# One two-row broadcast over 128 partitions for the digits of a pair of picked columns

## What was changed

The loop over the two digits goes away: one DMA reads both rows and writes both to every partition. The digit tiles, the one-hot tiles and the buffers that the digits borrow have 128 partitions in place of 125, ScalarE works on 128, and the semaphore counts 16 for a pair in place of 32. TensorE still reads 125 of the 128 partitions.

```diff
-        self.digit = m.sb("digit", [NP, ring, 2, PAIR * P]) if digit is None else digit
+        self.digit = m.sb("digit", [P, ring, 2, PAIR * P]) if digit is None else digit
...
-        self.hot = m.sb("hot", [NP, ring, BLOCKS + 1, PAIR * P], F32R)
+        self.hot = m.sb("hot", [P, ring, BLOCKS + 1, PAIR * P], F32R)
...
-        for d in range(2):
-            row = self.spots[d:d + 1, at, :].rearrange("d c e -> d (c e)")
-            sp.dma_start(self.digit[:, k, d, :], row.to_broadcast([NP, PAIR * P])).then_inc(self.digit_in[k], 16)
+        both = self.spots[0:2, at, :].rearrange("(o d) c e -> o d (c e)", o=1)
+        sp.dma_start(self.digit[:, k, :, :], both.to_broadcast([P, 2, PAIR * P])).then_inc(self.digit_in[k], 16)
...
-            wait(act, self.digit_in[j], (i * len(range(j, len(self.units), ring)) + v // ring + 1) * 32)
+            wait(act, self.digit_in[j], (i * len(range(j, len(self.units), ring)) + v // ring + 1) * 16)
...
-                           bias=self.marks.own[0:NP, q:q + 1]).then_inc(self.apart, 1)
+                           bias=self.marks.own[:, q:q + 1]).then_inc(self.apart, 1)
...
-        pe.matmul(out, self.hot[:, k, BLOCKS, edges],
+        pe.matmul(out, self.hot[0:NP, k, BLOCKS, edges],
...
-        digit = g.pen[0:NP, 0:4 * unit].rearrange("p (r d n) -> p r d n", r=2, d=2)
+        digit = g.pen[:, 0:4 * unit].rearrange("p (r d n) -> p r d n", r=2, d=2)
...
-        g.rooted = m.sb("rooted", [NP, NJ, D])
+        g.rooted_all = m.sb("rooted", [P, NJ, D])
+        g.rooted = g.rooted_all[0:NP]
```

More of the change, by code:

```diff
@@ L282, in pick_piece @@
             for s in range(2):
-                ins = pe.matmul(out, self.hot[:, k, q, edges],
+                ins = pe.matmul(out, self.hot[0:NP, k, q, edges],
                                 self.table[:, q, s, of.start * LOW:of.stop * LOW], start=False,
@@ L1056, in gcn_edges @@
         unit = PAIR * P
-        digit = g.pen[0:NP, 0:4 * unit].rearrange("p (r d n) -> p r d n", r=2, d=2)
-        early_digit = g.pen[0:NP, 4 * unit:6 * unit].rearrange("p (r d n) -> p r d n", r=1, d=2)
+        digit = g.pen[:, 0:4 * unit].rearrange("p (r d n) -> p r d n", r=2, d=2)
+        early_digit = g.pen[:, 4 * unit:6 * unit].rearrange("p (r d n) -> p r d n", r=1, d=2)
         work, cum = (g.pen[0:NP, n:n + NJ] for n in (6 * unit, 7 * unit))
@@ L1640, in mlp_edges @@
         marks = Marks(nc, stack, "mlp", D // 2)
-        digit = g.rooted[:, :, :].rearrange("p j f -> p (j f)")[:, 0:8 * PAIR * P].rearrange(
+        digit = g.rooted_all[:, :, :].rearrange("p j f -> p (j f)")[:, 0:8 * PAIR * P].rearrange(
             "p (r d n) -> p r d n", r=4, d=2)
```

## What the kernel has to compute

```python
x = _layernorm(x + gcn(x, src, dst))        # sum over edges of scaled, encoded rows h0[src]
x = _layernorm(x + spline(x, src, dst))     # sum over edges of basis-weighted rows
x = _layernorm(x + attention(x, src, dst))  # softmax over the edges of a node, rows x[src]
x = _layernorm(x + edge_mlp(x, src, dst))   # max over the edges of a node of an MLP of x[src], x[dst], edge_attr
```

## The kernel as it stood

| | us |
|---|---|
| median of three runs (14,870.3 to 14,877.77) | 14,873.62 |
| profiled execution: its time / its span | 14,857.52 / 14,855.8 |
| busy: PE / DVE / ACT / POOL | 8,801 / 8,907 / 6,180 / 10,837 |
| gcn, 530 to 3,400: POOL gathers, busy + idle ahead of them | 2,169.9 + 693.2 |
| attention, 7,750 to 10,960: POOL gathers | 2,284.3 + 855.8 |
| mlp, 11,250 to 14,680: POOL gathers | 2,579.2 + 830.6 |
| digit broadcasts of attention / gcn (with its early ones) / mlp | x750 / x550 + x300 / x400, 125 KB each |

### Profiler output for the unedited kernel

How to read it: one execution, slowest core, us unless ns; L and a number is a source line. 1 busy time by engine, 2 the same in 40 slices (tenths; PEclk the granted TensorE clock), 3 DMA queues, 4 the chain that set the end, 5 groups by cost and what they waited for, 6 DMA issues and landing times. The chain is left out here.

```text
span 14855.8 us, 198836 instructions
## 1 busy us (share of the span) xinstructions
PE 8801.4 (59%) x50824; PEld 8427.1 (57%) x50824; DVE 8907.4 (60%) x29478; ACT 6180.4 (42%) x16229; POOL 10837.1 (73%) x11336
## 2 busy tenths in 40 slices
PE   8799999993000000000018888888855888888884
PEld 7799999992000000000018888888844888888784
DVE  8666666664676667666655555555543555555554
ACT  1345454553444444444424334433322444444442
POOL 5777777775777777777767777777757777777776
PEclk6788899895555555555559999999977988889897
DMA  1233333333444444444423333333322222332231
GB/s 39 55 70 72 71 71 71 71 72 97 130 130 129 130 130 130 130 129 130 130 68 78 75 78 76 77 74 78 74 48 60 71 75 71 76 75 72 74 75 41
DMA packets 836435, 1262.82 MB, mean 85 GB/s; under 512 B 224274, under 2 KB 617718, under 8 KB 835343
## 3 DMA queue, kind: packets, MB, share of 16 engines
q0 software_dynamic: 411888, 596.93, 21.8%
q1 hardware_dynamic: 424214, 662.77, 13.6%
HBM read 969.49 MB, written 289.38 MB: 85 GB/s over the span
## 5 line engine op out<-in xcount | busy, mean ns | idle before, releaser
L176 POOL DMA_INDIRECT spln_rows<-spline_rows,spln_idx x3125 | 2990.1, 957 | 1020.1 <-issue 951.2
L176 POOL DMA_INDIRECT edge_mlp_ends<-node_rows,edge_mlp_idx x2725 | 2579.2, 947 | 830.6 <-issue 830.6
L176 POOL DMA_INDIRECT attn_rows<-att_rows,attn_idx x2375 | 2284.3, 962 | 855.8 <-issue 692.1
L283 PE MATMUL attn_out_ps<-attn_pick_table,attn_pick_hot 125*128 125x400 f32 (+1 forms) x12000 | 2691.6, 368 | 0.0
L176 POOL DMA_INDIRECT gcn_rows<-node_rows,gcn_idx x2275 | 2169.9, 954 | 693.2 <-issue 693.2
L283 PEld LDWEIGHTS attn_out_ps<-attn_pick_table,attn_pick_hot 125*128 125x128 f32 x12000 | 2337.9, 197 | 106.8
L648 PE MATMUL carry_ps<-g_ident,g_tail 128*32 128x128 f32 (+1 forms) x4 | 1.5, 382 | 3988.7 <-PEq L1312 3976.4
L648 PEld LDWEIGHTS carry_ps<-g_ident,g_tail 128*32 128x32 f32 (+1 forms) x4 | 0.5, 117 | 3989.7 <-issue 3989.7
L283 PE MATMUL gcn_out_ps<-gcn_pick_table,gcn_pick_hot 125*128 125x400 f32 x8800 | 1920.6, 363 | 0.0
L283 PEld LDWEIGHTS gcn_out_ps<-gcn_pick_table,gcn_pick_hot 125*128 125x128 f32 x8800 | 1750.4, 203 | 3.0
L252 ACT ACTIVATE attn_pick_hot<-attn_pick_digit,attn_marks_own 125x256 fp32r<-125x256 f32 x1875 | 786.7, 495 | 1924.8 <-DMA attn_pick_digit<-digit_rows 1738.3
(11 more groups left out here) (359 smaller groups left out, 18442.6 us busy)
## 6 DMA issues: line engine op xcount, KB each, us to landing
attn_pick_digit<-digit_rows SPq DMA_DIRECT2D x750, 125.0 KB
g_pen<-digit_rows SPq DMA_DIRECT2D x550, 125.0 KB
run<-attn_running SPq DMA_DIRECT2D x125, 425.0 KB, 3.1
run<-gcn_running SPq DMA_DIRECT2D x125, 400.0 KB, 2.6
spln_rows<-spline_rows,spln_idx POOLq DMA_INDIRECT x3125, 2.8
run<-spln_running SPq DMA_DIRECT2D x125, 400.0 KB
fill_rows<-attn_zero_slot SPq DMA_DIRECT2D x125, 400.0 KB, 9.0
g_rooted<-digit_rows SPq DMA_DIRECT2D x400, 125.0 KB
```

What stands on the lines that cost most here:

```text
L176: pool.indirect_dma_start(rows[:, b, t, :], None, table, bass.IndirectOffsetOnAxis(ap=idx[:, b, t:t + 1], axis=0)).then_inc(gathered[b], 16)
L283: ins = pe.matmul(out, self.hot[:, k, q, edges], self.table[:, q, s, of.start * LOW:of.stop * LOW], start=False, stop=(q, s) == (BLOCKS - ...
```

## A guess before measuring

Attention's digit loop (25.7 us a slot) loses about 2.2 us until GpSimd's 23.7 us binds: at most 250 us, counted as 180 us after start, tail and uneven slots. Forecast 14,690 us, range 14,630 to 14,800.

## Timing with the edit

The edit saved 0.89% of the run time.

The changed kernel takes 14,739.24 us (median of four runs, 14,733.89 to 14,749.37) against 14,871.96 us of the kernel before beside it: a ratio of 0.9911, 95% interval 0.9894 to 0.9928, 133 us less. The profiled execution has a span of 14,736.6 us, 119 us under the span before.

What follows compares the result with a forecast made beforehand.

Steps and rivals of the forecast that it cites:

- Only attention moves: Gcn and mlp, almost filled by GpSimd's gathers, should gain little; attention has some 250 us of 3,210 us open.
- The loop through the digits sets the slot: In attention, digit load, squares, Exp and scan form a loop of 25.7 us a slot; ScalarE waits 1,718 us for digits.
- Five engines before: A 125-partition digit broadcast seems to run on five DMA engines, at a share of 0.33 and 93 GB/s.
- the two digit rows and not the partitions would be spread: Rival: digit rows spread on two engines, 6.7 us a pair, 4 us more a slot, about 15,370 us; slower 0.04.
- One issue less as a gain: In attention's digit loop, one DMA issue less per pair counts among the 2.2 us won, for some 0.4 us.
- 2.2 us off the loop: In attention, faster digit transfer and one issue less take about 2.2 us off the loop of 25.7 us.
- the faster transfer: A pair's digits in attention's loop take 0.9 us for 256 KB, in place of 2.7 us for 250 KB.
- The 300 GB/s: Rate assumed for the 128-partition digit broadcast, some 300 GB/s; 128-partition transfers reach 343 GB/s at share 0.96.
- GpSimd's 23.7 us binds: In attention, GpSimd's gathers and issue time, 2,957 us over 125 slots, then set the slot at 23.7 us.
- the 250 us: The most attention can win before GpSimd binds: 2.0 us a slot, 250 us.
- The size of the gain: In attention, 1.45 us a slot counted as won, 180 us in all.
- lump allowance for start, tail and uneven slots: In attention, lowers the counted gain from at most 2.0 us to 1.45 us a slot, 250 to 180 us.

## Review

### Why the prediction was right, and which steps failed

The main cause of the measured 133 us is the step from 125 to 128 partitions. It spreads a digit broadcast over all sixteen DMA engines in place of five, and in attention that lets the first pair of digits land earlier in the loop of scan, digits, squares, Exp and next scan. With the 128 partitions alone and two broadcasts as before the kernel took 14,709.9 us against 14,890.8 us (181 us less); with the merging alone, over 125 partitions, 14,919.5 us against 14,889.1 us (30 us more). On the chip where the 128 partitions alone took 14,709.9 us the change as made took 14,753.0 us: the merging gave back 43 us.

- **Only attention moves: right.** From first to last gather gcn kept 2,862 and 2,861 us, mlp 3,409 and 3,409 us; attention up to its last Exp went from 3,229 to 3,099 us.
- **The loop through the digits sets the slot: right.** The slot went from 25.67 to 24.60 us, and of its three steps only the one in which the digits land shrank by more than 0.1 us, from 7.61 to 6.62 us. With the old broadcasts kept and only issued a slot earlier the kernel took 14,666.5 us, less than the change.
- **Five engines before: right.** The queue of the digits held 32.8% of the sixteen engines for 324 packets in 3 us; after the change it moved 304 packets in 1 us at 93.6%, at 49 ns a packet both times. That the two digit rows and not the partitions would be spread, for some 15,370 us, didn't come true.
- **One issue less as a gain: wrong.** The prediction counted the dropped issue among the 2.2 us won, for some 0.4 us. Two broadcasts over 128 partitions bring the first squares 6.28 us after the store's issue, the merged one 6.68 us, on one chip: 0.40 us lost in place of won. Why is not settled; the runs only show that merging also costs at 125 partitions, where the second pair came late as well.
- **2.2 us off the loop: mis-sized.** It came to 1.07 us a slot. The term that failed is the faster transfer, put at 1.8 us (from 2.7 us for 250 KB to 0.9 us for 256 KB, at some 300 GB/s): with the 128 partitions alone the first squares come 1.33 us sooner behind the store's issue (7.61 to 6.28 us). Both ends were taken too short. Counted over the slots of attention, the first 250 digit packets of a slot took 4.4 us on average from the start of the first to the end of the last, the first 256 of the changed kernel 2.9 us. The 300 GB/s came from large transfers at full share. The first pair moves right behind the slot's store, and there a slot of the changed kernel shows 240 packets in 3 us, all queues together at 85 GB/s, although the queue held 73.8% of the engines. With the digits issued ahead of the store the first squares came 4.7 us after the first issue in place of 5.95 us, and the kernel took 14,636.6 us.
- **GpSimd's 23.7 us binds: not reached.** The gathers' own pace was 24.0 us a slot (2,282.4 us busy and 716.3 us between one and the next, over 125 slots), the loop at 24.6 us still a little slower, so the gathers ran ahead of it: the last Exp starts 84 us behind the last gather. Only the kernel before with its digits issued a slot earlier and the changed one with its digits ahead of the store were bound by the gathers: there the last Exp starts under 4 us behind the last gather, and a slot takes 23.9 and 23.7 us. The second of them took 14,636.6 us against 14,889.1 us, and so won the 250 us that the prediction took for the most.
- **The size of the gain: in part luck.** The prediction counted 180 us of these 250 us, with a lump allowance for start, tail and uneven slots; what kept the gain at 133 us was the landing. Without the allowance the same steps give some 14,620 us, further from the measured 14,739 us and below the stated range.

### What to carry to other kernels

Let a DMA's outer dimension be 128 where three idle partitions cost nothing: here that alone was worth 181 us. But first ask why its landing is waited for: issuing the slow broadcasts a slot earlier gave 223 us (14,666 us against 14,889 us), more than making them faster. And with the changed kernel's broadcasts, issuing them ahead of a store that nobody waits for soon brought the ratio to the kernel before from 0.9906 to 0.9831. Merging two DMAs saves issues, not necessarily landing time: change the shape and the number apart.

### What the runs showed of the hardware

The packets of the first pair are slow right behind the store on sixteen engines. The changed kernel, 8,421 to 8,424 us:

```profile
DMA packets 259, 0.26 MB, mean 85 GB/s; under 512 B 21, under 2 KB 256, under 8 KB 258
## 3 DMA queue, kind: packets, MB, share of 16 engines
q1 hardware_dynamic: 240, 0.24, 73.8%
q0 software_dynamic: 18, 0.01, 1.3%
```

73.8% of sixteen engines for 3 us over 240 packets are 148 ns each; a little later 304 packets took 49 ns each. Over all slots of attention the first 256 digit packets took 111 ns on average, and 78 ns in the run that issued the digits ahead of the store; on five engines, in the kernel before, the first 250 took 71 ns. What holds them wasn't settled: with the digits ahead of the store they moved sooner, but not at full pace in every slot.

Five engines also held up the gathers' packets. In the kernel before, 56 packets of the gathers' queue took 38.8% of the engines over 3 us while digits were on the way, 333 ns each; in the stretch above 18 took 1.3%, 35 ns. Over all of attention the gathers' 1 KB packets that start within 0.5 us of a digit packet took 392 ns on average before and 128 ns after. That hardly reached the gathers' pace: one took 962 ns before and 961 ns after.
